# New keys' probabilities turned as 32 columns, their values kept in two buffers from partition 0

### What does this kernel compute?

```python
q, k, v = projections of x;  q, k = rope(rmsnorm(q)), rope(rmsnorm(k))
kc = k_cache[block_table].reshape(bsz, 512, HK, D);  vc = likewise
k_all = concatenate([kc, k], axis=1)          # 512 cached + 32 new keys
v_all = concatenate([vc, v], axis=1)
scores = einsum('bqhd,bkhd->bhqk', q, k_all) * SCALE, masked beyond the cached length
probs  = softmax(scores)
o      = einsum('bhqk,bkhd->bqhd', probs, v_all)
x = x + o @ Wo.T;   x = x + second_layer(x)
```

### What does the change do?

The last block of probabilities is now exactly the 32 new columns, turned into partitions 0 to 31 of PT. The values of the new keys stand on partitions 0 to 31 as well, for each sequence apart, in two buffers that alternate by tile; ScalarE copies them straight from PROJ in four instructions, and the second copy (`keep_v`) is gone. The last product of a pair contracts over 32 rows where it had 128. The copy from PT to pT stays as wide as it was.

```diff
-        v_next = sb("v_next", [P, GK * D])
-        v_own = sb("v_own", [P, ROWS, GK * D])
+        v_new = sb("v_new", [SEQ, 2, ROWS, GK * D])
...
         def new_rows(b):
-            return slice(L - b * SEQ, L - b * SEQ + P)
+            return slice(b * SEQ, (b + 1) * SEQ)
...
-                nc.tensor.transpose(PT[:, L:L + P], probs[:, p % 2, new_rows(b)], ident[:, :]
+                nc.tensor.transpose(PT[0:SEQ, L:L + P], probs[:, p % 2, L:KEYS], ident[:, :]
                                     ).then_inc(sm["pT_done"], 1)
...
                 if p == 0:
-                    pe.wait_ge(sm["v_own_ready"], i + 1)
+                    pe.wait_ge(sm["raw_ready"], i * NBLK + 1)
...
-                nc.tensor.matmul(O[:, 0:P], v_own[:, b, cols], pT[:, L:L + P], start=False, stop=True
+                nc.tensor.matmul(O[:, 0:P], v_new[:, i % 2, b, cols], pT[0:SEQ, L:L + P], start=False, stop=True
                                  ).then_inc(sm["pv_done"], 1)
...
                 if k == 0:
                     nc.scalar.activation(raw[:, 0:GK * D], PROJ[:, 0:GK * D], ACT.Copy)
-                    act.wait_ge(sm["v_own_ready"], i)
-                    nc.scalar.activation(v_next[:, :], PROJ[:, GK * D:512], ACT.Copy).then_inc(sm["raw_ready"], 1)
+                    act.wait_ge(sm["pv_done"], CREDIT + max(i - 1, 0) * PAIRS)
+                    for b in range(ROWS):
+                        kept = nc.scalar.activation(v_new[:, i % 2, b, :], PROJ[new_rows(b), GK * D:512], ACT.Copy)
+                    kept.then_inc(sm["raw_ready"], 1)
...
-            def keep_v(i):
-                act.wait_ge(sm["raw_ready"], i * NBLK + 1)
-                act.wait_ge(sm["pv_done"], CREDIT + i * PAIRS)
-                act.nop(nofuse=True)
-                for b in range(ROWS):
-                    rows = slice(b * SEQ, (b + 1) * SEQ)
-                    kept = nc.scalar.activation(v_own[rows, b, :], v_next[rows, :], ACT.Copy)
-                kept.then_inc(sm["v_own_ready"], 1)
...
                         take_qT(i + 1, 1)
-                        keep_v(i + 1)
                         exponent(i + 1, 1)
...
-            V.memset(probs[:, :, KEYS:L + P], 0.0)
+            V.memset(PT[:, L:L + P], 0.0)
...
-            G.memset(v_own[:, :, :], 0.0).then_inc(sm["v_zero"], 1)
```

More of the change, by code:

```diff
@@ L144, in program @@
         MISC = pb("MISC", [P, 512])
-        names = ("pos_in row_in row_ready consts_in lang_in bt_in ident_ready iota_ready setup trig const_ready idx_ready v_zero "
+        names = ("pos_in row_in row_ready consts_in lang_in bt_in ident_ready iota_ready setup trig const_ready idx_ready "
                  "stage0_in stage1_in w1_in w_hi_ready w_lo_ready xT_in x_hi_ready x_ready y_init y_in y_added y_stored "
                  "proj_done raw_ready sq_ready ms_ready pow_ready uv_ready sum_ready rot_ready table_ready "
-                 "kT_new_done kT_new_hi_ready kT_new_ready slots_ready q_turned qT_hi_ready qT_ready v_own_ready "
+                 "kT_new_done kT_new_hi_ready kT_new_ready slots_ready q_turned qT_hi_ready qT_ready "
                  "kT_done kT_hi_ready kT_ready mask_made mask_stored mask0_in mask1_in "
@@ L238, in program @@
         w1_stage = soft[:, 0:KC * 512].rearrange("p (c n) -> p c n", c=KC)
-        pages_i = v_own.bitcast(I32)[:, 0:2, :].rearrange("p b n -> p (b n)")
-        pages_f = v_own[:, 2:4, :].rearrange("p b n -> p (b n)")
+        pages_i = q_rot.bitcast(I32)[:, 0, :]
+        pages_f = q_rot[:, 1, :]
         key_index = rope_v[:, :]
@@ L756, in _ @@
             take_kT(0, 2)
-            act.wait_ge(sm["v_zero"], 1)
-            keep_v(0)
             exponent(0, 1)
```

### Where does the old version spend its time?

How to read it: one execution, slowest core, us unless ns; L and a number is a source line. 1 busy time by engine, 2 the same in 40 slices (tenths; PEclk the granted TensorE clock), 3 DMA queues, 4 the chain that set the end, 5 groups by cost and what they waited for, 6 DMA issues and landing times. The chain is left out here.

```text
span 1382.6 us, 26516 instructions
## 1 busy us (share of the span) xinstructions
PE 1303.4 (94%) x8896; PEld 1167.7 (84%) x8896; DVE 897.0 (65%) x2237; ACT 872.6 (63%) x2412; POOL 929.7 (67%) x1129
## 2 busy tenths in 40 slices
PE   4899999998999999999899999999999999999999
PEld 3788888987888898888788888888888888988887
DVE  7765666667676666657766566666767666666644
ACT  5666666666666666666666666666766666666640
POOL 7766766777676676667676667677767676767600
PEclk9999999999999999999999999999999999999999
DMA  6654444546554545444655454455656445454511
GB/s 228 210 174 144 133 129 132 162 138 193 158 179 131 161 131 153 139 144 142 192 174 171 135 152 125 123 152 161 196 157 190 124 138 156 132 153 128 159 53 61
DMA packets 73302, 207.77 MB, mean 150 GB/s; under 512 B 12177, under 2 KB 12465, under 8 KB 73009
## 3 DMA queue, kind: packets, MB, share of 16 engines
q0 software_dynamic: 40960, 134.25, 33.5%
q1 hardware_dynamic: 31392, 69.53, 15.8%
q10 hardware_dynamic: 816, 2.29, 0.5%
HBM read 195.77 MB, written 12.36 MB: 151 GB/s over the span
## 5 line engine op out<-in xcount | busy, mean ns | idle before, releaser
L1135 POOL DMA_INDIRECT kv_rows<-in_kv,step_idx x512 | 522.7, 1021 | 166.5 <-issue 140.3
L695 ACT ACTIVATE soft<-soft,min_all 128x544 f32<-128x544 f32 x256 | 191.5, 748 | 236.6 <-DVE min_all L892 177.6
L469 PEld LDWEIGHTS O<-pT,kv_rows 128*128 128x128 f32 x2048 | 261.0, 191 | 33.0 <-ACT pT L682 15.8
L469 PE MATMUL O<-pT,kv_rows 128*128 128x128 f32 x2048 | 273.9, 277 | 12.6 <-ACT pT L682 10.5
L892 DVE CUSTOM_DVE_ANT_0 soft<-SX,mask 128x544 f32<-128x544 f32 x256 | 184.6, 721 | 153.6 <-PE SX L188 118.6
L188 PE MATMUL SX<-kT,qT_hi 128*128 128x288 f32 (+1 forms) x1024 | 222.5, 306 | 2.0 <-DVE qT_lo L926 2.0
L682 ACT ACTIVATE pT<-PT 128x640 f32<-128x640 f32 x256 | 179.7, 702 | 32.4 <-PE PT L458 26.2
L414 PE MATMUL KT<-ident,kv_rows 128*128 128x128 f32 x1024 | 158.9, 278 | 30.7 <-DVE kT L912 12.6
L1155 POOL TENSOR_TENSOR rstd<-meansq,minus_half 128x4 f32<-128x4 f32 (+1 forms) x96 | 104.1, 1084 | 120.5 <-DVE meansq L880 118.8
L908 DVE TENSOR_TENSOR oT_lo<-O,oT_hi 128x128 fp32r<-128x128 f32 x256 | 74.0, 289 | 163.1 <-ACT oT_hi L689 123.6
L912 DVE TENSOR_TENSOR kT<-KT,kT 128x512 fp32r<-128x512 f32 x256 | 175.4, 685 | 1.8 <-ACT kT L654 1.7
(11 more groups left out here) (209 smaller groups left out, 2475.5 us busy)
## 6 DMA issues: line engine op xcount, KB each, us to landing
mask<-mask_rows SPq DMA_DIRECT2D x64, 272.0 KB
stage<-in_wqkv SPq DMA_DIRECT2D x22, 512.0 KB
x_raw<-in_xT SPq DMA_DIRECT2D x32, 256.0 KB
kv_rows<-in_kv,step_idx POOLq DMA_INDIRECT x512
stage<-in_wo SPq DMA_DIRECT2D x16, 512.0 KB
y_tile<-y_running SPq DMA_DIRECT2D x32, 256.0 KB
y_running<-y_tile SPq DMA_DIRECT2D x31, 256.0 KB
out<-kv_rows SPq DMA_DIRECT2D x8, 256.0 KB, 2.0
```

The costliest lines, as they stand in the source:

```text
L469: nc.tensor.matmul(O[:, 0:P], kv_rows[:, b, c, GK * D + h * D:GK * D + (h + 1) * D], pT[:, c * P:(c + 1) * P], start=c == 0, stop=False)
L695: nc.scalar.activation(probs[:, p % 2, 0:KEYS], scores[:, p % 2, :], ACT.Exp, bias=min_all[:, p:p + 1], scale=-1.0, accum_out=den[:, p:p + ...
L1135: G.indirect_dma_start(kv_rows[:, b, c, :], None, kv[:, :], bass.IndirectOffsetOnAxis(ap=step_idx[:, b * LC + c:b * LC + c + 1], axis=0)). ...
```

### What were the times without the change?

| | |
|---|---|
| time, median of 3 runs | 1381.18 us (1380.15 to 1387.6) |
| profiled execution, its time | 1384.44 us |
| its span | 1382.6 us |
| PE busy | 1303.4 us, 94% |
| PEld busy | 1167.7 us, 84% |
| VectorE busy | 897.0 us, 65% |
| ScalarE busy | 872.6 us, 63% |
| GpSimd busy | 929.7 us, 67% |
| granted TensorE clock, mean | 0.995 of full speed |

### What happened to the run time?

The edit cost 2.6% of the run time.

The kernel became slower: 1418.61 us, median of 10 runs (1415.69 to 1423.87), against 1382.17 us for the kernel before in the same session (10 runs, 1380.0 to 1390.76). The ratio is 1.0258, with a 95% interval of 1.0235 to 1.0281. The time is outside the forecast range of 1354 to 1412 us, and on the other side of the forecast.

The account below looks back on a forecast made before the run. The prediction took TensorE, busy 94% of the span, to bound the kernel. From 1381 us it took off 13 for the narrower turned block and added 1 for ScalarE's later output copy: about 1369 us, range 1354 to 1412.

Parts of the forecast that it names:

- The step that failed: Last product of a pair, with the new values: keeps 128 stationary and 128 moving columns, only loses rows; counted as nothing.
- The rival: 32-wide turned block among full-size neighbours: TensorE runs empty, 0.16 us per pair, 41 us; three chances in ten.
- The gain of the narrow turned block: Turned last block, 32 stationary columns instead of 128: TensorE slot shorter by 0.05 us a pair, 13 us in all.
- the case that gives nothing: Turned last block: if the moving side, the identity's 128 columns, limits its slot, the slot falls by nothing.
- ScalarE's copies: Four value copies before the first pair's output copy, delaying it some 0.8 us against a projection between; 1 us in all.

### Why was the prediction wrong?

**The main cause.** The product with the new values now contracts over 32 rows between products of 128, and TensorE loses time on the way into that form and on the way back: 0.35 us a pair in the trace. That accounts for about 30 of the 36 us by which the kernel became slower. Nothing else in the change has a comparable weight. With the 32 rows alone put into the kernel before, it took 1.0224 times as long (1.0187 to 1.0261); with 128 rows put back into the changed kernel, 1.0050 (1.0031 to 1.0069), where the full change took 1.0258. With a second product of each pair cut to 32 rows, right beside the first, the ratio was 1.0256, as with one; with two full-height blocks between the two cut ones the kernel took 69 us more than that. So it is a price per visit, not per product.

**The step that failed.** The prediction said that the product with the new values "only loses rows" and counted nothing for it. The count of columns that the product loads and streams did stay the same, but its time in a stream is not its columns alone. In the kernel before, its weight load started together with the product ahead of it, 0.11 us before its own product; at the change of height the load started about 0.2 us after the product ahead of it, at the same moment as its own product (at 630.66 us of the trace, both), and the same came again at the first full-height load behind it. That TensorE runs empty in these gaps is the reading of them: the ends of products are modelled in the trace, and no row shows the array itself.

**The rival had the right kind of cost, at the wrong instruction and too small.** The prediction named a gap between 32-wide and full-size instructions as the strongest way to the other side, put it at the last turned block, priced it at one gap of 0.16 us per pair (41 us, for 1410 us) and gave it three chances in ten. The turned block, 32 columns wide, opens none; the gaps stand at the 32-row product, on both sides of it, 0.35 us together. So the nearness of the 1410 us to the measured 1418.61 is mostly luck: of 90 us (0.35 us times 256 pairs) only about a third reached the time. TensorE had idled 79 us before and idled 48 us after, and since its busy time rose by only 66.5 us, short waits inside it must have shrunk too. The Trainium skill, TensorEngine Tiling, Key Properties, states that changing the tiling mode drains TensorE. The traces agree for the form 32*128 (0.35 us a visit); for 128*32 they show no cost, its slot stayed at 0.11 us. They list the rows and columns in use and not the mode, so whether that block changes the mode is not shown.

**The gain of the narrow turned block.** Turning the last block as 32 columns was put at 0.05 us a pair, 13 us, a choice between nothing and 0.08 us. Its weight load did fall from 140 to 97 ns, but the slot stayed at 0.11 us. The identity's 128 columns still stream past, which the prediction itself named as the case that gives nothing. With the block wide and with it narrow, and 128 rows in the product both times, the kernel differed by 0.39 points, about 5 us (1 to 10 us by the intervals), so the term was put too high; as the two were measured on two chips, even the 5 us are rough.

**ScalarE's copies.** The four copies of the new values, which now stand before the first pair's output copy, were put at 1 us. With ScalarE's part of the change alone the kernel took 1380.41 us against 1367.83, 0.89% more (0.62 to 1.17), about 12 us. The prediction saw that the first pair's output copy would come 0.8 us later, and it did (2.08 us after the first product of its pair instead of 1.31); it took for granted that the projection in between covers this. The mean stretch between the products of the first two pairs grew by less than 0.1 us; the one from the second pair to the third grew from 4.41 to 4.74 us, mainly at a wait for VectorE's step on the keys, which makes some 3 of the 12 us. How the rest reaches TensorE was not settled. The copies cost time though the change took ScalarE from 872.6 to 857.9 us of busy time; this points to their place in its order and not to their length, but no run moved the copies alone, so that is argued and not shown.

**The sum in points.** The full change took 2.58% more, some 36 us. Run by run that is +0.89 for ScalarE's part, -0.39 for the narrow block and +2.07 for the 32 rows (1.0258 over 1.0050). That they add up follows from how they are made, each from one run to the next. The independent number is the 32 rows alone in the kernel before, +2.24 (1.87 to 2.61), and it agrees with the 2.07. The runs stood on different chips, each compared with the kernel before on its own, so the two small ones are rough. Not tried: a product over 64 rows, and the 32-row product at another place in the stream.

### What carries over to other kernels?

Before cutting a contraction to 32 rows in the midst of full-height work, count the visits to the short form, not the rows saved: here each cost TensorE 0.35 us, of which about a third reached the kernel's time, while the same product padded with zero rows to full height kept the usual step of 0.11 us. If short products are needed, put them side by side, so that they share one visit; two together cost here what one did. And when copies move on an engine that is far from busy, look at what now stands behind them in its order: ScalarE's part alone made this kernel 0.9% slower, though ScalarE had less to do.

### What did the hardware show that was not expected?

- A 32-row product between 128-row ones: 1.40 us instead of 1.11 from the first product with cached values to the next turned block, and 0.06 us more over the turned blocks behind it. A 96-row product in the same place: 1.11 us.
- The price lies at the two changes of height, about 0.2 us on the way in and 0.15 on the way out, each spread over two steps. Between two 32-row products side by side the step is 0.11 us, as between full ones.
- A turned block of 32 columns (form 128*32) has a shorter weight load, 97 against 140 ns, and the same slot of 0.11 us; it opens no gap between blocks of 128.
- The price is seen only in part in the mean of the short product itself (322 against 275 ns); some of it is in the idle time before its weight load (30.9 us in all) and some in the untouched turned blocks behind it (167.1 against 154.1 us).
